# A fused attention and feed-forward kernel on 8 cores: mask additions, probability turns, query projection and the start of the long stage in another order and in other banks

## The chip, the cores and the metric

The program runs on the 8 cores of one Trainium2 chip. Each core gets one of the two batches (4 cores each) and computes the final rows of one quarter of it. The cores do not talk to each other. The time is the device time of the slowest core, in microseconds.

## What is computed

Four blocks with residual sums follow each other on `x` of shape (2, 1024, 128), all in float32, each behind a layer norm:

```python
x = x + attn_a(layernorm(x))   # 16 heads of 64, relative keys, band |i-j| <= 16
x = x + ffn(layernorm(x))      # r * (relu(k)^2 @ W_v), mixed with the row before
x = x + attn_b(layernorm(x))   # 16 heads of 8
x = x + ffn(layernorm(x))
```

In the second attention numerator and denominator are summed apart, and every pair of rows has its own quotient, so no sum over keys can be pulled out:

```python
q = elu(q) + 1;  k = elu(k) + 1
attn_num   = einsum('bhid,bhjd->bhij', rope(q), rope(k))
attn_denom = einsum('bhid,bhjd->bhij', q, k)
out = einsum('bhij,bhjd->bhid', attn_num / attn_denom, v)
```

## The kernel before

Every engine has a program of its own, written out by hand; semaphores alone order them. Nothing is reordered by a scheduler, so an instruction that waits holds everything behind it on its engine. PE is TensorE, DVE is VectorE, ACT is ScalarE, POOL is GpSimd and SP is the DMA queue. PSUM has 8 banks.

**First attention (to about 118 us).** The 1024 rows are handled as two chunks `c` of 512. In each, 8 pairs of heads `p` run through a pipeline: PE projects queries and keys (`proj`, L654 and L658), computes the window's scores (`scores`, L675), DVE adds the relative logits and takes the maximum (`add_relative`, L1339 and L1343), POOL subtracts it (`sub_max`, L452), ACT takes the exponential (`exp_s`, L1063), DVE sums and inverts (`total`, L1348 and L1351), POOL scales (`norm`, L457), PE turns the probabilities (`turn_probs`, L689) and ACT copies them out (`evac_probs`, L1067). The relative logits of the window come back from memory as `rm`; to them the band's mask is added, one row block and one half of the heads at a time (`add_mask`, L447 on POOL and L1293 on DVE). The second half of the heads in chunk 0 needs four such additions, two on each engine, before pair 4.

Beside this the four row blocks of chunk 1 get their relative logits (`relative(4)` to `relative(7)`, L623, banks from `R_LATE`), and `value_weights` multiplies W_v by W_o into banks 3 and 4, which ACT empties (L1072, semaphore `wvo_ev`). After pair 7, `weigh_values` (L711) and `values_out` (L721) make the output of the chunk.

**First feed-forward and the rows of the second attention (to about 155 us).** They go in three units of 4, 2 and 2 blocks of rows, the first inside chunk 1. `stay_warm` (L592) issues matmuls on zeros between them. A core needs queries for its own 257 rows only. The kernel is the same on all cores, so DVE picks them out of the turned rows `x3` with four flags `mine` (`select_queries`, L1470 and L1473, one flag per quarter), and PE multiplies the picked rows by two weight matrices (`project_queries`, L794) into banks 0 and 1.

**Long stage (155 to 219 us).** Heads are taken in 4 quads of 4 and keys in 8 blocks: 32 steps `s`. A step is `den(s)` on PE (L921, four denominators of 128x257, three into banks 4 to 6 and one into bank 7 or 0), `log(s)` and `inverse(s)` on ACT for three of them (L1207, L1212), `divide(s)` on DVE for the fourth (L1557), and `z(s)` on PE (L960), which multiplies the quotients by features of rotated key and value. `den(s)` waits for `log(s-1)`, since banks 4 to 6 exist once. The features of a quad are made by POOL (`features`, L481), double buffered. ACT copies a finished quad's sums out (L1217), POOL multiplies them by the rotated queries (`gather`, L535) and PE projects them (`output`, L967). The rotated queries pass through memory: SP stores them (L411) and loads them spread (L415). POOL also picks the core's own rows for the last residual (`select_rows`, L503 to L513).

**Last feed-forward (219 us to the end).** `last_outputs` (L941) closes three banks; DVE takes the statistics (L1572), ACT the root, DVE normalises (L1581), PE turns (L993) behind 16 of the zero matmuls of `WARM_END`.

The order around the change on PE, before:

```python
            t.wait_ge(mq_first, 1)
            den(0)
            stay_warm(idle_late, WARM_DEN[0], DVE_BANKS[1])
            den(1)
            t.wait_ge(qp_swap, 1)
            stay_warm(idle_late, WARM_DEN[1], Z_BANKS[0])
            t.wait_ge(b_v, len(UNITS))
            for s in range(STEPS_B):
                if s + 2 < STEPS_B:
                    den(s + 2)
                z(s)
                if s == 0:
                    turn_keys(2)
```

## Time and profile before

| What | Value |
|---|---|
| median of 3 runs | 233.71 us (233.49 to 234.3) |
| the profiled execution, slowest core | 233.71 us |
| its span, core 0 (slowest) | 231.9 us |
| spans of the 8 cores | 230.5 to 231.9 us |
| outside the span | 1.8 us |
| PE busy | 213.9 us, 92% |
| DVE busy | 156.1 us, 67% |
| ACT busy | 134.7 us, 58% |
| POOL busy | 102.2 us, 44% |
| PE's granted clock | 1.00 on core 0 over the span |

The profile is of one execution of the program; its own time equals the median. Busy time of an engine is summed over stages with different limits. Starts are from the span's start on the core named, core 0 if none is. A releaser in brackets, as in `[0.89 <-ACT wvo L1072]`, is what ended the idle time in front of a row. A row of several instructions has their common span as its time; ends of matmuls are modelled, so a row of PE can reach a little into the next one.

### The profile page before, as it was taken

The page shows a single profiled execution, that of the slowest core. Times are in us where ns is not written, and L with a number is a line of the kernel's source. Part 1 is how long each engine was busy: PE and PEld are TensorE (multiplying, and loading weights), DVE is VectorE, ACT ScalarE, POOL GpSimd, SP SyncE. Part 2 cuts the span into 40 slices and gives each one's busy share as a digit, 9 for nine tenths or more (in the row PEclk, how much of TensorE's full clock was granted, in tenths as well). Part 3 has the DMA queues.
Part 4 walks back from the last instruction along what each step waited for, and adds up shares of the span by engine and source line. Part 5 has one row for each costly group of instructions (what it writes and reads, how often), then busy time and mean ns, then how long its engine had stood idle before and what let it go on. Part 6 is the DMA issues. An engine that isn't in the chain of part 4 may idle for free.

```text
span 231.9 us, 5040 instructions; the slowest of 8 cores (230.5 to 231.9 us)
## 1 busy us (share of the span) xinstructions
PE 213.9 (92%) x2017; PEld 145.1 (63%) x2020; DVE 156.1 (67%) x270; ACT 134.7 (58%) x228; POOL 102.2 (44%) x130
## 2 busy tenths in 40 slices
PE   7979999779989999999989997998999979999994
PEld 3754667556879976767789995554444434444652
DVE  5853759892511168889845546969999878898433
ACT  2316586466611138997832243539999788898212
POOL 4103059879078014555600900174997996020000
PEclk9999999999999999999999999999999999999999
DMA  5868699934997000000000000000060000000000
GB/s 155 245 186 216 150 288 262 176 96 147 220 205 111 3 0 3 0 3 0 4 3 0 0 3 1 0 0 3 23 175 9 1 0 3 0 3 0 3 0 23
DMA packets 12694, 15.77 MB, mean 68 GB/s; under 512 B 864, under 2 KB 9600, under 8 KB 12288
## 3 DMA queue, kind: packets, MB, share of 16 engines
q1 hardware_dynamic: 12672, 15.46, 28.3%
q8 instruction: 16, 0.26, 0.5%
q14 instruction: 6, 0.05, 0.1%
HBM read 12.49 MB, written 2.97 MB: 67 GB/s over the span
## 4 chain that ended last, share of the span: by engine, by line
PE 63%; POOL 10%; DVE 9%; ACT 8%; issue 4%; SPq 3%; DMA 3%; DVEq 0%; POOLq 0%; ACTq 0%
PE ps L721 13%; PE ps L711 7%; PE ps L658 6%; PE ps L654 6%; PE ps L960 5%; PE ps L675 4%; PE ps L921 3%; PE ps L623 3%; PE ps L592 3%; PE ps L689 2%; SPq L415 2%; ACT arena L1207 2%; DMA xw<-rotated 1%; ACT kt L1056 1%; POOL pt L481 1%
## 5 line engine op out<-in xcount | busy, mean ns | idle before, releaser
L1557 DVE RECIPROCAL arena<-ps 128x257 f32<-128x257 f32 x32 | 54.5, 1753 | 5.4 <-PE ps L921 5.4
L960 PE MATMUL ps<-arena,pt 128*64 128x257 f32 x256 | 34.6, 392 | 1.6 <-POOL pt L481 1.6
L721 PE MATMUL ps<-wvo,arena 128*128 128x128 f32 x256 | 30.8, 277 | 1.1 <-issue 1.1
L452 POOL TENSOR_TENSOR sm<-sm,mx 128x512 f32<-128x512 f32 x16 | 16.7, 1044 | 31.8 <-DVE mx L1343 31.5
L721 PEld LDWEIGHTS ps<-wvo,arena 128*128 128x128 f32 x256 | 29.4, 192 | 2.0 <-issue 1.3
L1207 ACT ACTIVATE arena<-ps 128x771 f32<-128x771 f32 x32 | 26.0, 812 | 6.6 <-PE ps L921 6.6
L1212 ACT ACTIVATE arena<-arena 128x771 f32<-128x771 f32 x32 | 27.1, 847 | 0.8
L960 PEld LDWEIGHTS ps<-arena,pt 128*64 128x64 f32 x256 | 15.7, 136 | 16.6 <-issue 11.3
L1356 DVE COPY arena<-ps 128x512 f32<-128x512 f32 x16 | 10.9, 685 | 19.7 <-PE ps L711 19.7
L921 PE MATMUL ps<-xw,kbuf 32*128 32x257 f32 x256 | 22.9, 427 | 1.2 <-ACT arena L1207 1.2
L447 POOL TENSOR_TENSOR rm<-rm,mask 128x512 f32<-128x512 f32 x12 | 13.5, 1149 | 22.2 <-DMA rm<-relative 22.2
L711 PE MATMUL ps<-pt,xw 64*128 64x128 f32 x256 | 17.7, 282 | 1.0 <-ACT pt L1067 0.7
L921 PEld LDWEIGHTS ps<-xw,kbuf 32*128 32x128 f32 x256 | 10.0, 183 | 13.6 <-ACT arena L1207 10.0
L658 PEld LDWEIGHTS ps<-xT,band 128*128 128x128 f32 x64 | 11.7, 190 | 10.6 <-issue 4.5
L654 PE MATMUL ps<-xT,band 128*128 128x512 f32 x32 | 17.5, 628 | 0.8 <-ACT xT L1038 0.8
L481 POOL TENSOR_TENSOR pt<-late 128x512 f32<-128x512 f32 (+2 forms) x24 | 17.8, 773 | 0.5 <-POOL late L474 0.2
L658 PE MATMUL ps<-xT,band 128*128 128x272 f32 x64 | 17.7, 399 | 0.2
L711 PEld LDWEIGHTS ps<-pt,xw 64*128 64x128 f32 x256 | 15.4, 187 | 3.3 <-issue 1.7
L1077 ACT COPY arena<-ps 128x512 f32<-128x512 f32 x16 | 9.4, 586 | 13.9 <-PE ps L711 13.8
L468 POOL TENSOR_TENSOR late<-kbuf,rest_in 128x256 f32<-128x256 f32 (+1 forms) x3 | 2.7, 913 | 27.7 <-DVE kbuf L1463 27.7
L1056 ACT COPY kt<-ps 64x544 f32<-64x544 f32 x22 | 13.3, 606 | 2.4 <-PE ps L658 2.1
L1339 DVE TENSOR_TENSOR sm<-ps,rm 128x512 f32<-128x512 f32 x16 | 10.8, 674 | 5.0 <-PE ps L675 3.9
(192 smaller groups left out, 356.5 us busy)
## 6 DMA issues: line engine op xcount, KB each, us to landing
rm<-relative SPq DMA_DIRECT2D x12, 256.0 KB, 6.0
xw<-normalised SPq DMA_DIRECT2D x4, 512.0 KB, 11.8
relative<-fbuf SPq DMA_DIRECT2D x6, 264.0 KB, 2.6
rest_in<-in_rest SPq DMA_DIRECT2D x1, 1543.5 KB, 16.1
band<-in_band SPq DMA_DIRECT2D x1, 1028.0 KB, 9.2
xw<-rotated SPq DMA_DIRECT2D x8, 128.5 KB, 3.0
rm<-relative SPq DMA_DIRECT2D x8, 128.0 KB, 3.5
arena<-in_value SPq DMA_DIRECT2D x1, 1024.0 KB, 11.7
```

Of the source, the lines that this page charges most:

```text
L452: g.tensor_tensor(sm[:, n % 2], sm[:, n % 2], over_window, ALU.subtract).then_inc(sub_done, 1)
L481: ins_ = g.tensor_tensor(wf[:, quad % 2, r, first:first + n], rk[:, first:first + n, at].unsqueeze(3).broadcast_to([P, n, DB, DB]), v_tok[ ...
L654: t.matmul(ps[:, 0, :], wq[:, p * P:(p + 1) * P], xT[:, HALO + c * CH:HALO + (c + 1) * CH], start=True, stop=True).then_inc(q_ps, 1)
L658: mm = t.matmul(ps[:, 1 + k, 0:KH], wk[:, p * P:(p + 1) * P], xT[:, c * CH + k * KH:c * CH + (k + 1) * KH], start=True, stop=True)
L711: mm = t.matmul(ps[:, STEP_BANKS[c][v % 2] + par, w * P:(w + 1) * P].rearrange("p (g t) -> p g t", t=SUB), xwin[rows, c, win, :], pt[rows, ...
L721: mm = t.matmul(ps[:, Y_BANKS[c * 2 + k // 2], (k % 2) * P:(k % 2 + 1) * P], zh[:, h, k * P:(k + 1) * P], wvo[:, h, :], start=(h == 0), st ...
L921: mm = t.matmul(ps[:, bank, 0:NQ], kT[rows, jb * P:(jb + 1) * P], mq[rows, quad, :], start=True, stop=True)
L960: mm = t.matmul(ps[h * D:(h + 1) * D, Z_BANKS[pair], 0:NQ], wf[:, quad % 2, r, jb].rearrange("p a d -> p (a d)"), r_buf[:, jb, r, :], star ...
L1056: ins_ = a.copy(kt_bufs[buf][rows, par, :].rearrange("p (a t) -> p a t", a=2), ps[rows, 1:3, 0:KH])
L1207: a.activation(r_buf[:, jb, 0:ACT_ROWS, :], ps[:, ACT_BANK:ACT_BANK + ACT_ROWS, 0:NQ], ACT.Ln).then_inc(ln_done, 1)
L1212: a.activation(v, v, ACT.Exp, scale=-1.0).then_inc(r_act, 1)
L1557: d.reciprocal(r_buf[:, s % BLK, ACT_ROWS, :], ps[:, DVE_BANKS[s % 2], 0:NQ]).then_inc(r_dve, 1)
```

## The change

1. **Masks of chunk 0.** The two additions on DVE and the two on POOL for the second half of the heads come one pair earlier.
2. **Banks and waits at the end of chunk 0.** `relative(4)` goes to banks 0 and 1, which the projections have left, and no longer waits for `wvo_ev`; `relative(5)` goes to banks 3 and 4 and does. `relative(7)` waits for two evacuations instead of one. The turn of pair 5 goes to bank 2 instead of 7.
3. **Flagged query weights.** POOL multiplies both weight matrices by each of the four flags (8 operations of 128x128, into the space of `rm`, after chunk 1's probabilities). PE then projects all four quarters of `x3` into the same two banks (5 and 6) and lets them add up: six matmuls take the place of 12 zero matmuls, the last two stand where `project_queries` stood. DVE's four `select_queries` are gone. Two more zero matmuls go in front of the last two.
4. **The long stage's first steps.** `den(0)` also waits for `qp_swap`, since banks 5 and 6 must be empty. `z(0)` and `z(1)` come ahead of `den(2)` and `den(3)`, `turn_keys(2)` after `z(2)`; three zero matmuls go. ACT takes `inverse(0)` and `inverse(1)` at once, and the small exponentials and the copy of the keys later. DVE divides twice before `elu_one(2)`.
5. **Third quad.** POOL makes its features ahead of `select_rows`.
6. **Split statistics.** `last_outputs` signals each of the three banks, and DVE takes each one's statistics when it is closed.

```diff
-R_LATE = {4: 3, 5: 0, 6: 5, 7: 3}
+R_LATE = {4: 0, 5: 3, 6: 5, 7: 3}
-TURN_BANKS = {NC * NP_ - 2: 2}
+TURN_BANKS = {NP_ - 3: 2, NC * NP_ - 2: 2}
-WARM_TAIL = (6, 2, 12, 4, 3)
-WARM_DEN = (3, 3)
+WARM_TAIL = (6, 2, 0, 2, 3)
+QUERY_BANKS = (5, 6)
+WARM_DEN = (3,)
...
@@ gpsimd (and the same for 0 and 2 on vector)
-                    if (c, p) == (0, 2):
+                    if (c, p) == (0, 1):
                         g.wait_ge(rm_in[2], 64)
                         add_mask(1, 1)
-                    if (c, p) == (0, 3):
+                    if (c, p) == (0, 2):
                         add_mask(3, 1)
...
+            g.wait_ge(s_added, NC * NP_)
+            for quarter in range(QUARTERS):
+                for k, w in enumerate((R["wqkv"][:, 0:E], R["wq_swap"])):
+                    ins_ = g.tensor_scalar(own_w[:, quarter, k], w, R["mine"][:, quarter:quarter + 1], None, ALU.mult)
+            ins_.then_inc(own_w_done, 1)
             rotation(0)
...
                 gather(pair)
+                if pair % 2 and pair // 2 + 2 < QUADS:
+                    features(pair // 2 + 2, 0, BLK)
                 if pair == 1:
                     select_rows()
-                if pair % 2 and pair // 2 + 2 < QUADS:
-                    features(pair // 2 + 2, 0, BLK)
...
@@ tensor
-            def project_queries():
-                t.wait_ge(x3_sel, QUARTERS)
-                for k, w in enumerate((R["wqkv"][:, 0:E], R["wq_swap"])):
-                    t.matmul(ps[:, k, 0:NQ], w, x3q, start=True, stop=True).then_inc(qp_ps, 1)
+            def project_queries(quarter):
+                for k in range(2):
+                    mm = t.matmul(ps[:, QUERY_BANKS[k], 0:NQ], own_w[:, quarter, k, :], x3[:, quarter * OWN:quarter * OWN + NQ],
+                                  start=(quarter == 0), stop=(quarter == QUARTERS - 1))
+                    if quarter == QUARTERS - 1:
+                        mm.then_inc(qp_ps, 1)
...
+                        relative(CB)
                         t.wait_ge(wvo_ev, 4)
-                        relative(CB)
                         relative(CB + 1)
...
-                    t.wait_ge(r_ev, HALVES * CB + 1)
+                    t.wait_ge(r_ev, HALVES * CB + 2)
                     relative(CB + 3)
                     turn_probs(c, NP_ - 2)
-                    t.wait_ge(r_ev, HALVES * CB + 2)
+                    t.wait_ge(pt_ev, NP_ - 2)
                     proj(1, 0)
...
+            t.wait_ge(own_w_done, 1)
+            for quarter in range(QUARTERS - 1):
+                project_queries(quarter)
...
-            project_queries()
+            t.wait_ge(b_tev, len(UNITS))
+            project_queries(QUARTERS - 1)
...
-                if s + 2 < STEPS_B:
+                if s < 2:
+                    z(s)
+                if s + 2 < STEPS_B:
                     den(s + 2)
-                z(s)
-                if s == 0:
+                if s >= 2:
+                    z(s)
+                if s == 2:
                     turn_keys(2)
...
@@ scalar
             log(0)
+            inverse(0)
+            log(1)
+            inverse(1)
             exp_neg(2)
-            log(1)
-            inverse(0)
+            log(2)
             exp_query(1)
-            inverse(1)
-            log(2)
-            keep_keys(2)
             inverse(2)
             for s in range(3, STEPS_B):
                 log(s)
+                if s == 4:
+                    keep_keys(2)
...
@@ vector
-            for quarter in range(QUARTERS - 1):
-                select_queries(quarter)
...
-            select_queries(QUARTERS - 1)
...
             divide(0)
+            divide(1)
             elu_one(2)
-            for s in range(1, STEPS_B):
+            for s in range(2, STEPS_B):
...
-            d.wait_ge(x4_ps, 1)
             for k in range(QSEL):
+                d.wait_ge(x4_ps, k + 1)
                 ins_ = d.bn_stats(stat[:, k, :], x4[:, k, :])
```

POOL in chunk 0, from the subtractions of pairs 0 and 1 (L452, now L455) on; `rm` gets the mask (L447, now L450), `rec_done` belongs to the scaling (L457, now L460). Before:

```order
L452 TENSOR_TENSOR sm<-sm,mx 128x512 [waits mx_done] x2
L457 TENSOR_TENSOR pr<-pr,rtot 128x512 [waits rec_done]
L452 TENSOR_TENSOR sm<-sm,mx 128x512 [waits mx_done]
L447 TENSOR_TENSOR rm<-rm,mask 128x512 [waits rm_in2]
L457 TENSOR_TENSOR pr<-pr,rtot 128x512 [waits rec_done]
L452 TENSOR_TENSOR sm<-sm,mx 128x512 [waits mx_done]
L447 TENSOR_TENSOR rm<-rm,mask 128x512
L457 TENSOR_TENSOR x<-x,rtot 128x512 [waits rec_done]
```

Now:

```order
L455 TENSOR_TENSOR sm<-sm,mx 128x512 [waits mx_done] x2
L450 TENSOR_TENSOR rm<-rm,mask 128x512 [waits rm_in2]
L460 TENSOR_TENSOR pr<-pr,rtot 128x512 [waits rec_done]
L455 TENSOR_TENSOR sm<-sm,mx 128x512 [waits mx_done]
L450 TENSOR_TENSOR rm<-rm,mask 128x512
L460 TENSOR_TENSOR pr<-pr,rtot 128x512 [waits rec_done]
L455 TENSOR_TENSOR sm<-sm,mx 128x512 [waits mx_done]
L460 TENSOR_TENSOR x<-x,rtot 128x512 [waits rec_done]
```

Both mask additions stand one pass earlier: the first ahead of the first scaling, the second ahead of the second.

PE at the end of chunk 0, behind the scores of pair 7 (the rows of `kbuf,xT` are the relative logits, those of `ident` the turns of pairs 4 and 5). Before:

```order
L623 MATMUL ps<-kbuf,xT 128x264 [waits wvo_ev]
L623 MATMUL ps<-kbuf,xT 128x264 x3
L689 MATMUL ps<-ident,pr 128x128 [waits pt_ev,norm_done]
L689 MATMUL ps<-ident,pr 128x128 x3
L689 MATMUL ps<-ident,x 128x128 [waits pt_ev,norm_done]
L689 MATMUL ps<-ident,x 128x128 x3
L623 MATMUL ps<-kbuf,xT 128x264 [waits s_added]
```

Now:

```order
L631 MATMUL ps<-kbuf,xT 128x264 x2
L631 MATMUL ps<-kbuf,xT 128x264 [waits wvo_ev]
L631 MATMUL ps<-kbuf,xT 128x264
L697 MATMUL ps<-ident,pr 128x128 [waits pt_ev,norm_done]
L697 MATMUL ps<-ident,pr 128x128 x3
L697 MATMUL ps<-ident,x 128x128 [waits k_ev,norm_done]
L697 MATMUL ps<-ident,x 128x128 x3
L631 MATMUL ps<-kbuf,xT 128x264 [waits s_added]
```

The first relative logits lost their wait, and the turn of pair 5 waits for `k_ev` instead of `pt_ev`.

PE at the start of the long stage, from `den(0)` on; L921 (now L936) is `den`, L960 (now L976) is `z`. Before:

```order
L921 MATMUL ps<-xw,kbuf 128x257 [waits key_kept,mq_first]
L921 MATMUL ps<-xw,kbuf 128x257 x3
L592 MATMUL ps<-mask 128x512 x3
L921 MATMUL ps<-xw,kbuf 128x257 [waits key_kept,ln_done]
L921 MATMUL ps<-xw,kbuf 128x257 x3
L592 MATMUL ps<-mask 128x512 [waits qp_swap]
L592 MATMUL ps<-mask 128x512 x2
L921 MATMUL ps<-xw,kbuf 128x257 [waits r_dve,key_kept,ln_done,b_v]
L921 MATMUL ps<-xw,kbuf 128x257 x3
L960 MATMUL ps<-arena,pt 64x257 [waits wf_done,r_dve,r_act]
L960 MATMUL ps<-arena,pt 64x257 x3
```

Now:

```order
L936 MATMUL ps<-xw,kbuf 128x257 [waits key_kept,qp_swap,mq_first]
L936 MATMUL ps<-xw,kbuf 128x257 x3
L600 MATMUL ps<-mask 128x512 x3
L936 MATMUL ps<-xw,kbuf 128x257 [waits key_kept,ln_done]
L936 MATMUL ps<-xw,kbuf 128x257 x3
L976 MATMUL ps<-arena,pt 64x257 [waits r_dve,wf_done,r_act,b_v]
L976 MATMUL ps<-arena,pt 64x257 x3
L936 MATMUL ps<-xw,kbuf 128x257 [waits key_kept,r_dve,ln_done]
L936 MATMUL ps<-xw,kbuf 128x257 x3
L976 MATMUL ps<-arena,pt 64x257 [waits wf_done,r_dve,r_act]
L976 MATMUL ps<-arena,pt 64x257 x3
```

A `z` stands behind `den(1)` and behind `den(2)`; before, the first `z` came behind `den(2)`.

## Rows read from the trace of the kernel before

**Rows 1.** The page: busy time of each engine.

```profile
PE 213.9 (92%) x2017; PEld 145.1 (63%) x2020; DVE 156.1 (67%) x270; ACT 134.7 (58%) x228; POOL 102.2 (44%) x130
```

**Rows 2.** Span and granted clock of a core.

```profile
core 4: 231.3 us, clock 0.999
```

**Rows 3.** The chain that ended last: start us, us, what.

```profile
176.62 1.23 POOL xq L503
...
185.49 2.26 POOL pt L481 x3
...
220.71 3.40 PE ps L592 x15
```

**Rows 4.** Timeline of the first chunk, core 0: start us, us, engine line, idle before.

```profile
35.04 1.04 POOL L452 TENSOR_TENSOR sm<-sm,mx 128x512 f32<-128x512 f32 x1 [0.94 <-DVE mx L1343]
...
41.18 0.69 DVE L1339 TENSOR_TENSOR sm<-ps,rm 128x512 f32<-128x512 f32 x1 [1.07 <-POOL rm L447]
...
42.10 0.66 PE L689 MATMUL ps<-ident,x 128*128 128x128 f32 x4 [1.35 <-POOL x L457]
...
45.61 1.08 PE L675 MATMUL ps<-late 128*32 128x128 f32 x32
...
47.58 2.05 PE L623 MATMUL ps<-kbuf,xT 128*128 128x264 f32 x8 [0.89 <-ACT wvo L1072]
...
53.51 1.02 PE L654 MATMUL ps<-xT,band 128*128 128x512 f32 x2
...
59.36 5.24 PE L711 MATMUL ps<-pt,xw 64*128 64x128 f32 x80 [0.32 <-ACT kt L1056]
```

**Rows 5.** Line L372's transfers issued in the window 23.5 to 26 us, core 0.

```profile
L372 SPq DMA_DIRECT2D rm<-relative x4: 303/432/433, 23.8 to 25.1; - x4
...
DMA to landing us min/median/max: 3.7/4.9/7.8
```

**Rows 6.** Who waited for whom: us in total, times, longest us.

```profile
POOL late L468 <- DVE kbuf L1463: 27.7, 2, 15.8
```

**Rows 7.** Timeline, line L1392 beside a POOL operation (86.05) and alone (115.95), and what follows.

```profile
86.05 1.82 DVE L1392 TENSOR_SCALAR fbuf<-fbuf,mv,rstd 128x128 f32<-128x128 f32 x4
...
115.95 1.10 DVE L1392 TENSOR_SCALAR fbuf<-x_tok,mv,rstd 128x128 f32<-128x128 f32 x4
...
117.76 0.69 DVE L1356 COPY arena<-ps 128x512 f32<-128x512 f32 x1 [0.71 <-PE ps L711]
...
119.03 3.74 PE L721 MATMUL ps<-wvo,arena 128*128 128x128 f32 x32
```

**Rows 8.** Timeline of the queries, core 0.

```profile
151.43 0.37 ACT L1120 COPY x<-ps 128x256 f32<-128x256 f32 x1 [0.77 <-PE ps L770]
...
152.43 1.13 PE L794 MATMUL ps<-qt,rest_in 128*128 128x257 f32 x4 [0.18 <-DVE qt L1473]
...
155.17 0.72 PE L921 MATMUL ps<-xw,kbuf 32*128 32x257 f32 x8
```

**Rows 9.** Timeline of the long stage's first steps, core 0.

```profile
156.21 1.75 DVE L1557 RECIPROCAL arena<-ps 128x257 f32<-128x257 f32 x1
...
164.28 0.71 PE L921 MATMUL ps<-xw,kbuf 32*128 32x257 f32 x8
...
164.93 1.09 PE L960 MATMUL ps<-arena,pt 128*64 128x257 f32 x8
...
165.05 0.81 ACT L1207 ACTIVATE arena<-ps 128x771 f32<-128x771 f32 x1
```

**Rows 10.** Timeline: TensorE at the second quad's start and at the third's, core 0.

```profile
174.60 0.72 PE L921 MATMUL ps<-xw,kbuf 32*128 32x257 f32 x8 [0.25 <-ACT arena L1207]
...
189.85 1.09 PE L960 MATMUL ps<-arena,pt 128*64 128x257 f32 x8 [1.62 <-POOL pt L481]
```

**Rows 11.** Timeline: TensorE at the third quad's start, core 4.

```profile
189.25 1.09 PE L960 MATMUL ps<-arena,pt 128*64 128x257 f32 x8 [0.69 <-ACT arena L1212]
```

**Rows 12.** Timeline: the statistics of the last three banks, core 0.

```profile
220.70 0.69 DVE L1572 BATCH_NORM_STATS2 stat<-ps 128x6 f32<-128x128 f32 x3 [1.26 <-PE ps L941]
```

More of the change, by code:

```diff
@@ L254, in program @@
         r_buf = arena[:].rearrange("p (k h t) -> p k h t", k=BLK, h=ROWG)
+        own_w = rm[:].rearrange("p k a w h -> p (k a w h)")[:, 0:QUARTERS * 2 * E].rearrange("p (i a e) -> p i a e", i=QUARTERS, a=2)
         sm_flat = sm[:].rearrange("p a k w h -> p (a k w h)")
@@ L316, in program @@
             "wf_done den_a den_d ln_done r_act r_dve z_ps z_ev g_done g_last o_ps o_ev")
-        x4_ps, out_stored = sems("x4_ps out_stored")
+        x4_ps, out_stored, own_w_done = sems("x4_ps out_stored own_w_done")
         LAST = len(UNITS) + 1
@@ L681, in turn_probs @@
                 t.wait_ge(norm_done, n + 1)
-                if n == NC * NP_ - 1:
+                if n - 1 in TURN_BANKS:
                     t.wait_ge(pt_ev, n - 1)
                 elif n in TURN_BANKS:
-                    t.wait_ge(k_ev, NC * NP_)
+                    t.wait_ge(k_ev, (c + 1) * NP_)
                 else:
@@ L941, in last_outputs @@
                         mm = t.matmul(x4[:, k, :], g_pad[:, p % 2, k * P:(k + 1) * P], wout[:, p, :], start=False, stop=(p == NP_ - 1))
-                mm.then_inc(x4_ps, 1)
+                        if p == NP_ - 1:
+                            mm.then_inc(x4_ps, 1)
             def z(s):
@@ L969, in _ @@
             t.wait_ge(mq_first, 1)
+            t.wait_ge(qp_swap, 1)
             den(0)
@@ L972, in _ @@
             den(1)
-            t.wait_ge(qp_swap, 1)
-            stay_warm(idle_late, WARM_DEN[1], Z_BANKS[0])
             t.wait_ge(b_v, len(UNITS))
             for s in range(STEPS_B):
+                if s < 2:
+                    z(s)
                 if s + 2 < STEPS_B:
                     den(s + 2)
-                z(s)
-                if s == 0:
+                if s >= 2:
+                    z(s)
+                if s == 2:
                     turn_keys(2)
@@ L1201, in _ @@
             a.wait_ge(qp_ps, 2)
-            a.activation(q_elu[:, 1, :], ps[:, 1, 0:NQ], ACT.Identity, bias=R["bq"][:, 1:2]).then_inc(qp_swap, 1)
+            a.activation(q_elu[:, 1, :], ps[:, QUERY_BANKS[1], 0:NQ], ACT.Identity, bias=R["bq"][:, 1:2]).then_inc(qp_swap, 1)
             def log(s):
@@ L1463, in elu_one @@
                 d.scalar_tensor_tensor(kf[:, at], kf[:, at], 0.0, kneg[:, at], ALU.max, ALU.add).then_inc(b_elu, 1)
-            def select_queries(quarter):
-                mine = R["mine"][:, quarter:quarter + 1]
-                src = x3[:, quarter * OWN:quarter * OWN + NQ]
-                if quarter == 0:
-                    d.tensor_scalar(x3q, src, mine, None, ALU.mult).then_inc(x3_sel, 1)
-                else:
-                    d.wait_ge(x3_sel, quarter)
-                    d.scalar_tensor_tensor(x3q, src, mine, x3q, ALU.mult, ALU.add).then_inc(x3_sel, 1)
             for c in range(NC):
@@ L1488, in _ @@
                         total(c, p - 1)
-                    if (c, p) == (0, 2):
+                    if (c, p) == (0, 1):
                         d.wait_ge(rm_in[2], 64)
                         add_mask(0, 1)
-                    if (c, p) == (0, 3):
+                    if (c, p) == (0, 2):
                         add_mask(2, 1)
@@ L1530, in _ @@
             norm_mid(1)
-            d.wait_ge(b_tev, 2)
-            for quarter in range(QUARTERS - 1):
-                select_queries(quarter)
             square_relu(flat(f_k[:, unit_rows(2)[2]]), ps[:, UNIT_BANKS[2][1], 0:UNITS[2][1] * P], len(UNITS))
@@ L1541, in _ @@
             norm_mid(2)
-            d.wait_ge(b_tev, 3)
-            select_queries(QUARTERS - 1)
             for dst, bound, signal in ((q_neg, ALU.min, qp_neg), (q_elu, ALU.max, qp_pos)):
                 d.wait_ge(qp_ps, 1)
-                d.tensor_scalar(dst[:, 0, :], ps[:, 0, 0:NQ], R["bq"][:, 0:1], 0.0, ALU.add, bound).then_inc(signal, 1)
+                d.tensor_scalar(dst[:, 0, :], ps[:, QUERY_BANKS[0], 0:NQ], R["bq"][:, 0:1], 0.0, ALU.add, bound).then_inc(signal, 1)
             d.wait_ge(qp_pos, 1)
```

## The prediction

> **What bounds the kernel now.** I read the page first. TensorE is busy 92% of the span and no other engine over 67% [rows 1], so a gain has to come out of the 18 us in which TensorE waits, or out of its own work. Then the cores: the slowest one has 231.9 us, core 4 has 231.3 us [rows 2], so a gain that only the slowest core has is worth little. The chain that ended last says where TensorE waits for others. It is mostly TensorE, but in the long stage it leaves it for 13 us: it goes through POOL's `select_rows` from 176.62 us and through POOL's `features` at 185.49 us, and near the end it goes through 15 zero matmuls [rows 3]. Last the timeline of the first chunk, where TensorE waits 1.35 us for a scaling of POOL at 42.10 us and 0.89 us for ACT's copies at 47.58 us [rows 4].
>
> **Sum against one execution.** The profiled execution took 233.71 us, which is also the median; 1.81 us of it lie outside the span of 231.9 us. I sum on core 0 and then ask which core is slowest.
>
> **Masks, gain 0.9 us.** In front of POOL's scaling of pair 2, which TensorE waits for at 42.10 us, POOL runs the same operations in the old order and in the new. In the old one it stood idle for 0.94 us before the subtraction at 35.04 us [rows 4]; in the new one a mask addition fills that hole, and the scaling ends 0.9 us earlier. On both engines the addition now blocks what is queued behind it until the windows are there: on DVE `add_relative(2)`, on POOL the first scaling. The last of the four transfers was issued at 25.1 us and the slowest took 7.8 us, so the data are there at 32.9 us [rows 5]. POOL wants them at 35.04 - 0.94 - 1.04 = 33.06 us. That is 0.15 us to spare, and every microsecond more costs up to one. DVE's wait of 1.07 us for POOL's mask at 41.18 us [rows 4] goes too; next there is DVE's own work, a little later on this path than POOL's. Bounds: nothing, and 0.94 + 0.5.
>
> **End of chunk 0, gain 1.4 us.** From the scores of pair 7 at 45.61 us to the next projection at 53.51 us are 7.90 us [rows 4]. TensorE's work in it: scores 1.0 us, four relative blocks at about 0.95 us each (two of them are the row of 2.05 us), three turns at 0.6 us: 6.7 us. So 1.2 us are waits: 0.89 us for `wvo_ev`, the rest for bank 7 and for `r_ev`. Each is met in the new order. The block in front of the `wvo_ev` wait covers it, the turn of pair 5 has a bank of its own, and `relative(7)` waits for an evacuation of DVE that then comes about 1 us ahead of it. ACT's small wait before pair 7 gives another 0.2 us. Bounds: 0 if one wait takes the place of another, 1.4 us since no more is waited. What follows to 59.36 us is the same projection, turn and key copy, which move along. From there to 83 us TensorE runs without a break over work that depends on ACT and DVE only step by step, and late masks and windows of chunk 1 are ready some 10 us before pair 0 asks for them. So both gains, 2.3 us together, reach the long stage.
>
> **Flagged weights, nothing.** POOL gets 8 operations of 128x128. I bound one by the operation of 128x512 that took 1.04 us [rows 4], 8.3 us in all. They lie in a wait of POOL of 27.7 - 15.8 = 11.9 us for the first unit's keys [rows 6], so they are free, though with that cover gone they would hold `rotation(0)`. On DVE they meet L1392: four operations took 1.10 us alone and 1.82 us beside a POOL operation [rows 7]. With 0.72 us more they end at 117.77 us, where DVE's next copy started at 117.76 us anyway. The Trainium skill, "SBUF — State Buffer", section on who interferes with whom, is harsher: the later one of two operations that want the shared ports stands still until the other is finished. That speaks against putting eight POOL operations beside this line, and it is the third rival below.
>
> **Query projection, gain 0.57 us.** Two matmuls took 1.13 us [rows 8], so six take at most 3.4 us, where 12 zero matmuls at 3.40/15 us [rows 3] took 2.7 us. Behind them TensorE idles 0.7 us for the turned rows, so they cost nothing. At the end the flags are no longer on the path: ACT's copy ends at 151.80 us, the projection started at 152.43 us after DVE's pick [rows 8], and now it can start at 151.86 us. DVE's three earlier picks ended when TensorE's product for the next DVE operation did; removing them gives nothing. Bounds 0.4 and 0.7 us.
>
> **First steps of the long stage, loss 0.6 us.** I count from the start T of `den(0)` (155.17 us). Before, `den(5)` started at T+9.11 [rows 8, 9], and `den(7)` two steps of 1.67 us later, at T+12.44. A step is 0.65 us for `den` and 1.02 us for `z` (164.28, 164.93, 165.95). Now `z(0)` comes first, and it needs `divide(0)`, which ends at 156.21 + 1.75 = T+2.79 [rows 9]. So `z(0)` starts at T+2.84, `den(2)` at T+3.86, `z(1)` at T+4.51, `den(3)` at T+5.53. Then `den(4)` stands directly behind `den(3)` and needs `log(3)`, which ends 0.77 + 0.81 us after that start, and behind `inverse(2)` 0.09 us later: T+7.26. TensorE idles 1.0 us there. `z(2)`, `turn_keys(2)`, `den(5)` at T+9.2. The copy of the keys waits for that turn and stands in front of `inverse(4)` and `log(5)`, so `den(6)` slips by another 0.5 us to T+11.4, and `den(7)` starts at T+13.08. That is 0.64 us later than before, and eats the 0.57 us. Bounds: 0, and one whole step of 1.67 us.
>
> **Third quad, gain 1.37 us on core 0.** At the second quad TensorE waited 0.25 us behind ACT's copies, at the third 1.62 us for the features [rows 10]. `select_rows` takes 185.49 - 176.62 = 8.9 us [rows 3] and now comes behind the features, which are then ready near 182 us, 6 us early. Late next are `gather(2)`, near 191 us and asked for at 195 us, and `features(3)`, 6 us before its quad. The query exponential that POOL waits for comes 1.5 us later from T, which eats into these reserves but not through. On core 4 the same wait was 0.69 us [rows 11], so its gain is 0.44 us.
>
> **Split statistics, nothing.** Two of three statistics of 0.23 us leave DVE's path [rows 12], but TensorE's turn stood behind the zero matmuls: their row ends at 220.71 + 3.40 = 224.11 us, and they are on the chain [rows 3]. Their number is unchanged.
>
> Core 0: 231.9 - 0.9 - 1.4 - 0.57 + 0.64 - 1.37 = 228.3 us. Core 4: 231.3 - 2.3 - 0.57 + 0.64 - 0.44 = 228.6 us, now the slowest. With 1.81 us outside: **230.4 us**, chance 0.60.
>
> **The rivals.**
> 1. At the end of chunk 0 one wait takes the place of another: `relative(7)` waits for two evacuations, and DVE reaches them late. For it speaks that DVE is the engine on which chunk 0's pairs queue. Without 1.2 us of the gain: 231.6 us, chance 0.14.
> 2. Both chunk 0 gains are given back before 155 us, in a later wait for a transfer or in the idle 1 us that TensorE has near 68 us. Against it, TensorE has no wait for a transfer there. 230.4 + 2.3 = 232.7 us, chance 0.10.
> 3. The flagged weights hold all four operations of L1392: 4 x 0.72 = 2.9 us. DVE's copy then starts at 117.05 + 2.9 = 119.95 us and ends at 120.6 us, where `values_out` started at 119.03 us [rows 7]: 1.6 us lost, 232.0 us, chance 0.07. It is what the skill's page would make of it; four single waits in sequence are not seen here.
> 4. The statistics count after all, because the zero matmuls do not hold TensorE: 0.46 us less, 229.9 us, chance 0.05.
> 5. Slower: the windows for the masks land late. Both engines then stand in front of them one pair earlier, and with them the whole pipeline of chunk 0. It decides from a landing 3.5 us later than 32.9 us. Were they to take twice the slowest one's 7.8 us [rows 5], they would land at 40.7 us, 7.6 us after POOL wants them: 230.4 + 7.6 = 238.0 us. The four landings seen, of 3.7 to 7.8 us, speak against it. Chance 0.04.
>
> **How the numbers follow.** 0.3% (0.7 us) is about what a measurement of this kernel can tell from no change, so faster means below 233.0 us. The forecast and rivals 1, 3 and 4 lie below it, and rival 2 in part. Faster 0.88, same 0.08, slower 0.04. The range goes from 229.4 us (upper bounds of the mask and query gains, no loss in the first steps) to 232.4 us, which holds rivals 1 and 3 and, with half of its gain back, part of rival 2.
>
> **What would show it.** The scores of pair 7 near 44.5 us and `weigh_values` near 57.1 us instead of 59.36 us. No wait of DVE for POOL's mask, and none of TensorE for ACT's L1072. The query projection directly behind ACT's copy. `den(7)` 13.1 us behind `den(0)`, with 1 us of idle TensorE in front of `den(4)`. No wait for POOL at the third quad on any core, and the zero matmuls still in front of the last turn. I am wrong if `weigh_values` starts later than 58.5 us, if POOL or DVE waits for the windows before pair 2, or if the first steps end earlier than before.

## The result, and the profile after

The changed kernel takes 230.83 us (median of 4 runs, 230.38 to 234.23) against 233.6 us (232.94 to 234.3): 0.9875 of the time, 95% interval 0.9836 to 0.9913. The profiled execution took 230.86 us. The forecast was 230.4 us. A second comparison gave 0.9878 (0.9836 to 0.992). Now and then an execution of any kernel here is slower as a whole, as the one of 234.23 us was, and the ratios leave such ones out.

On the page of the changed kernel, TensorE is as busy as before in microseconds [rows 1], so the gain came out of its waits:

```profile
span 229.0 us, 5036 instructions; the slowest of 8 cores (227.4 to 229.0 us)
...
PE 213.6 (93%) x2015; PEld 146.0 (64%) x2015; DVE 154.6 (68%) x266; ACT 134.8 (59%) x228; POOL 106.8 (47%) x138
```

The spans of the cores, with the granted clock. Core 0 went from 231.9 to 227.4 us, core 4 from 231.3 to 227.8 us [rows 2], and the slowest is now core 3, which had 231.4 us:

```profile
core 0: 227.4 us, clock 0.997
...
core 3: 229.0 us, clock 0.998
core 4: 227.8 us, clock 0.999
```

**Chunk 0.** The timeline of TensorE on core 0, for [rows 4]:

```profile
42.30 0.63 PE L697 MATMUL ps<-ident,x 128*128 128x128 f32 x4 [1.60 <-ACT pt L1085]
...
45.55 1.08 PE L683 MATMUL ps<-late 128*32 128x128 f32 x32
46.56 2.05 PE L631 MATMUL ps<-kbuf,xT 128*128 128x264 f32 x8
...
51.61 1.02 PE L662 MATMUL ps<-xT,band 128*128 128x512 f32 x2
...
55.98 1.16 PE L719 MATMUL ps<-pt,xw 64*128 64x128 f32 x16
57.46 1.80 PE L719 MATMUL ps<-pt,xw 64*128 64x128 f32 x27 [0.31 <-ACT kt L1074]
```

The reader should see two things. The turn of pair 2 is not earlier (42.10 us before), its wait is longer (1.35 us before), and the releaser is now ACT. And from there on no wait is left up to 57.46 us, where 59.36 us stood before. The scores of pair 7, forecast near 44.5 us, start at 45.55 us (45.61 us before), so nearly all of the gain lies behind them. ACT's own timeline shows what held it:

```profile
40.01 0.70 ACT L1081 ACTIVATE pr<-sm 128x512 f32<-128x512 f32 x1 [2.07 <-POOL sm L455]
40.62 1.05 ACT L1090 COPY wvo<-ps 128x512 f32<-128x512 f32 x2
41.56 0.59 ACT L1085 COPY pt<-ps 128x512 f32<-128x512 f32 x1
```

Before, the copy of pair 1's turned probabilities and POOL's scaling of pair 2 stood like this, and the scaling now:

```profile
41.02 1.03 POOL L457 TENSOR_TENSOR x<-x,rtot 128x512 f32<-128x512 f32 x1
41.15 0.59 ACT L1067 COPY pt<-ps 128x512 f32<-128x512 f32 x1
```

```profile
39.94 1.04 POOL L460 TENSOR_TENSOR x<-x,rtot 128x512 f32<-128x512 f32 x1
```

So POOL's scaling does end earlier, at 40.98 us instead of 42.05 us; 0.10 us of that is the earlier start of the whole chunk. ACT's copy ended at 41.74 us before, 0.31 us ahead of the scaling, and ends at 42.15 us now. That copy (L1085) stands behind two copies of value weights (L1090), and these behind an exponential that waited 2.07 us for POOL, whose subtraction comes behind the moved mask addition.

**Long stage.** TensorE from the query projection to the first steps, core 0, for [rows 8, 9]:

```profile
148.59 1.13 PE L802 MATMUL ps<-x,rm 128*128 128x257 f32 x4
...
151.32 0.72 PE L936 MATMUL ps<-xw,kbuf 32*128 32x257 f32 x8
...
154.36 1.09 PE L976 MATMUL ps<-arena,pt 128*64 128x257 f32 x8 [0.69 <-DVE arena L1560]
...
158.75 0.71 PE L936 MATMUL ps<-xw,kbuf 32*128 32x257 f32 x8 [0.99 <-ACT arena L1225]
```

and at the third quad, for [rows 10]; the wait for POOL is gone, on all cores, and only the one behind ACT, which the second quad has too, is left:

```profile
186.32 0.72 PE L936 MATMUL ps<-xw,kbuf 32*128 32x257 f32 x8 [0.26 <-ACT arena L1225]
```

In these two profiles a core starts up to 1 us earlier or later than another, so I compare distances between fixed points of TensorE's timeline: the turn of pair 0 (36.29 us on core 0), the first `weigh_values`, `den(0)`, and the last turn. Each is a difference of starts, and all eight cores agree within 0.03 us where only one number is given:

| distance, us | before | changed |
|---|---|---|
| turn of pair 0 to turn of pair 2 | 5.71 | 6.01 |
| turn of pair 0 to `weigh_values` | 21.50 | 19.69 |
| `weigh_values` to `den(0)` | 95.92 to 97.29, five cores 96.74 to 96.77 | 95.34 on seven cores, core 3 96.44 |
| `den(0)` to `den(7)` | 12.44 | 13.11 |
| `den(0)` to last turn | 67.85 (core 4) to 69.30 | 68.08 |
| last turn to last matmuls | 4.12 | 4.12 |

### The profile page after: what moved, and what is told of

Same layout as the page of the kernel before. It is cut to its first block, busy times and chain, and to the rows that moved or that the text cites. A ratio compares the mean times of both kernels' runs of the same rounds, so it can differ in the third digit from the quotient of the medians.

```text
span 229.0 us, 5036 instructions; the slowest of 8 cores (227.4 to 229.0 us)
## 1 busy us (share of the span) xinstructions
PE 213.6 (93%) x2015; PEld 146.0 (64%) x2015; DVE 154.6 (68%) x266; ACT 134.8 (59%) x228; POOL 106.8 (47%) x138
## 3 DMA queue, kind: packets, MB, share of 16 engines
HBM read 12.49 MB, written 2.97 MB: 67 GB/s over the span
## 4 chain that ended last, share of the span: by engine, by line
PE 71%; ACT 14%; DVE 8%; POOL 4%; issue 3%; DVEq 0%; ACTq 0%
PE ps L729 13%; PE ps L976 7%; PE ps L719 7%; PE ps L666 6%; PE ps L662 6%; PE ps L936 5%; ACT arena L1225 5%; ACT arena L1230 5%; PE ps L600 5%; PE ps L683 4%; PE ps L631 3%; PE ps L697 3%; PE ps L983 2%; ACT kt L1074 1%; POOL sm L455 1%
## 5 line engine op out<-in xcount | busy, mean ns | idle before, releaser
L976 PE MATMUL ps<-arena,pt 128*64 128x257 f32 x256 | 34.6, 392 | 0.7 <-DVE arena L1560 0.7
L455 POOL TENSOR_TENSOR sm<-sm,mx 128x512 f32<-128x512 f32 x16 | 16.7, 1044 | 31.1 <-DVE mx L1362 31.0
L976 PEld LDWEIGHTS ps<-arena,pt 128*64 128x64 f32 x256 | 15.8, 136 | 15.7 <-issue 10.8
L936 PE MATMUL ps<-xw,kbuf 32*128 32x257 f32 x256 | 22.9, 427 | 2.1 <-ACT arena L1225 1.9
L450 POOL TENSOR_TENSOR rm<-rm,mask 128x512 f32<-128x512 f32 x12 | 13.5, 1149 | 21.5 <-DMA rm<-relative 21.5
L936 PEld LDWEIGHTS ps<-xw,kbuf 32*128 32x128 f32 x256 | 10.0, 183 | 14.5 <-ACT arena L1225 11.4
```

The lines of the kernel that those rows point to most:

```text
L455: g.tensor_tensor(sm[:, n % 2], sm[:, n % 2], over_window, ALU.subtract).then_inc(sub_done, 1)
L936: mm = t.matmul(ps[:, bank, 0:NQ], kT[rows, jb * P:(jb + 1) * P], mq[rows, quad, :], start=True, stop=True)
L976: mm = t.matmul(ps[h * D:(h + 1) * D, Z_BANKS[pair], 0:NQ], wf[:, quad % 2, r, jb].rearrange("p a d -> p (a d)"), r_buf[:, jb, r, :], star ...
```

## The experiments

There were twelve, each compared with the kernel before; times are medians, and ratios are those to the kernel before. Its own median was 234.3 to 234.9 us in these comparisons and 233.6 us in the first, so the ratios can be set side by side and the times cannot. An interval of a ratio is some 0.4% either way, about 1 us. That is as much as most single edits are worth, so the times say little on one edit, while the distances repeat to 0.03 us.

### The changed kernel again

> The changed kernel itself once more, as the mark for the three others of this call: 0.9875 of the kernel before, 230.8 us. Anything within 0.3% of that is the spread of this comparison.

Measured: 0.9878 (0.9836 to 0.992). The distances are those of the table, but single cores have a late spot of their own: four came to `weigh_values` 0.06 to 0.76 us late, and five took 95.62 to 96.36 us from there to `den(0)`. On core 4 the windows for the masks landed late:

```profile
34.36 0.69 DVE L1312 TENSOR_TENSOR rm<-rm,mask 128x512 f32<-128x512 f32 x1 [1.21 <-DMA rm<-relative]
...
34.41 1.59 POOL L450 TENSOR_TENSOR rm<-rm,mask 128x512 f32<-128x512 f32 x1 [0.97 <-DMA rm<-relative]
```

Its `weigh_values` came 20.45 us behind the turn of pair 0 instead of 19.69. This is rival 5 in small: it exists, and costs 0.76 us and not 7.6. DVE waits on cores 2 and 5 too (0.23 and 0.21 us). The prediction had named such a wait as a sign that it was wrong, and the sign appeared. In the eleven profiles that have the new masks DVE waits for these windows on 8 of 88 cores, by 0.21 to 1.60 us; in the kernel before and in the profiles with the old masks it waits on none.

### Chunk 0: masks, end, and both

In e1 the masks go back on POOL, as shown, and on DVE likewise; in e2 the end of the chunk goes back, cut here to its core.

```diff
-                    if (c, p) == (0, 1):
+                    if (c, p) == (0, 2):
                         g.wait_ge(rm_in[2], 64)
                         add_mask(1, 1)
-                    if (c, p) == (0, 2):
+                    if (c, p) == (0, 3):
                         add_mask(3, 1)
```

> The changed kernel with the four late mask additions one pair later again, as before the change; all else as changed. Theory Q (ACT's queue took POOL's place): in the changed kernel the turn of pair 2 starts at 42.86 us on core 3, held 1.62 us by ACT's copy of pair 1, which stands behind the copies of the value weights; the masks can give nothing there beyond what that queue lets through, so putting them back makes weigh_values (58.01 us, the row of 32 passes; 56.54 us the first) 0 to 0.4 us later and the time 230.8 to 231.2 us. The prediction's term (0.9 us) says weigh_values 0.9 us later and 231.7 us.

```diff
-R_LATE = {4: 0, 5: 3, 6: 5, 7: 3}
+R_LATE = {4: 3, 5: 0, 6: 5, 7: 3}
-TURN_BANKS = {NP_ - 3: 2, NC * NP_ - 2: 2}
+TURN_BANKS = {NC * NP_ - 2: 2}
...
-                        relative(CB)
                         t.wait_ge(wvo_ev, 4)
+                        relative(CB)
```

> The changed kernel with the end of chunk 0 as before: the banks of the late relative blocks, the bank of pair 5's turn and the waits in front of relative(4), relative(7) and the projection. Theory Q: weigh_values moved 1.85 us in all and the masks have little share, so it goes back by 1.4 to 1.85 us and the time is 232.2 to 232.7 us. The prediction's term says 1.4 us, 232.2 us. If the two undone parts together (this run and e1) give clearly less than 1.85 us, they cover for each other.

Measured: 0.988 (0.9831 to 0.993) for e1 and 0.9908 (0.9878 to 0.9937) for e2. The distances to `weigh_values` make a table of two by two. Its waits are TensorE's on core 0, in order: turn of pair 2, turn of pair 3, `relative(4)`, turn of pair 5, `relative(7)`.

| masks | end | to `weigh_values`, us | waits, us |
|---|---|---|---|
| old | old (before) | 21.50 | 1.35, 0.19, 0.89, 0.77, 0 |
| new | old (e2) | 20.58 | 1.61, 0, 0, 0.77, 0 |
| old | new (e1) | 20.43 | 1.35, 0.19, 0, 0, 0.47 |
| new | new | 19.69 | 1.60, 0, 0, 0, 0 |

The masks alone give 0.92 us, the end alone 1.07, both 1.81. Theory Q's size for the masks, 0 to 0.4 us, falls: they are worth 0.74 us beside the new end, though nothing of it comes at the turn of pair 2. TensorE's rows of e2 show where the two overlap:

```profile
42.85 0.63 PE L697 MATMUL ps<-ident,x 128*128 128x128 f32 x4 [1.61 <-ACT pt L1085]
...
47.11 2.05 PE L631 MATMUL ps<-kbuf,xT 128*128 128x264 f32 x8
...
50.36 0.63 PE L697 MATMUL ps<-ident,x 128*128 128x128 f32 x4 [0.77 <-ACT pt L1085]
```

The relative block at 47.11 us has no wait, although it still stands behind the wait for `wvo_ev`: with the masks early, ACT has copied the value weights by then. The 0.89 us of [rows 4] went away by the masks alone, and in e1 by the order alone. It can be won only once. But e1 shows rival 1's wait in the flesh, 0.47 us of `relative(7)` for DVE, which needs the old masks to appear:

```profile
51.48 1.16 PE L631 MATMUL ps<-kbuf,xT 128*128 128x264 f32 x4 [0.47 <-DVE fbuf L1307]
```

So the two edits overlap by the 0.89 us and help each other by these 0.47 us. In the waits of the table the masks alone take 0.82 us, the end alone 1.19, and both 1.60, which is 0.41 less than the sum; in the distances only 0.18 us are lost (0.92 + 1.07 against 1.81).

### ACT's order at the turn of pair 2

```diff
-                    if c == 0 and p in FOLD_AT:
-                        evac_value_weights(FOLD_AT.index(p))
...
                     if p >= 3:
                         evac_probs(c, p - 3)
+                    if c == 0 and p in FOLD_AT:
+                        evac_value_weights(FOLD_AT.index(p))
```

> The changed kernel with ACT's copies of the value weights behind the copy of the turned probabilities instead of ahead of it, for pairs 1 and 3 of chunk 0. Theory Q: the copy of pair 1 starts at 41.25 us instead of 42.12, the turn of pair 2 at 41.9 us instead of 42.86 and weigh_values 0.9 us earlier; time 229.9 us. Rival D: DVE's queue binds next (it waits only 0.22 and 0.45 us for the scores of pairs 6 and 7), so that weigh_values comes 0.2 to 0.67 us earlier and the time is 230.2 to 230.6 us. Rival V: the value weights come late now and hold the second group or the block at 47.1 us: no gain.

> As e7 (ACT copies the turned probabilities before the value weights), and the late mask additions one pair later as before the change. In e7 the turn of pair 2 starts 5.04 us behind the turn of pair 0, in the changed kernel 6.01 us, in the kernel before 5.71 us. Theory (with ACT's queue out of the way, POOL is the holder at this turn, and the masks count at the place where the prediction put them): the turn of pair 2 comes 5.7 us behind that of pair 0, held by POOL, and weigh_values 20.4 us behind it as in e1 (e7: 18.8 us). Rival (masks and ACT's order are independent): 5.0 us and 19.5 us.

Measured: e7 0.9832 (0.9784 to 0.9879), e8 0.9871 (0.9831 to 0.9912). The turn of pair 2 comes 5.04 us behind that of pair 0 in e7 and 5.72 us in e8; `weigh_values` 18.8 us (median) and 20.44 us. TensorE in e7, then in e8:

```profile
42.11 0.63 PE L697 MATMUL ps<-ident,x 128*128 128x128 f32 x4 [0.63 <-ACT pt L1085]
```

```profile
42.69 0.66 PE L697 MATMUL ps<-ident,x 128*128 128x128 f32 x4 [1.36 <-POOL x L460]
```

So the turn has two holders. With the old masks POOL holds it, and ACT's order changes nothing (20.44 us against 20.43 in e1). With the new masks ACT's queue holds it, and its order is worth 0.89 us. With ACT out of the way the masks are worth 1.64 us. The rival of independence, 5.0 and 19.5 us, falls; so do D and V, since nearly all of the 0.97 us at the turn reached `weigh_values`.

### The query projection

The edit puts DVE's four picks back in place of the eight scalings of POOL, and the two matmuls on the picked rows in place of the eight on flagged weights (12 and 4 zero matmuls around, as before).

> The changed kernel with the queries picked by DVE again instead of the flagged weights (12 and 4 zero matmuls in front, as before), still in the new banks. Theory: from weigh_values to den(0) the changed kernel takes 95.34 us on an undisturbed core; here 95.9 us, the 0.58 us of the prediction's term; L1411 then takes 1.10 us instead of 1.16. Rival: nothing changes, because the wait of den(0) for the second projection is what holds it: 95.4 us.

Measured: 0.9861 (0.9812 to 0.991). `weigh_values` to `den(0)` takes 95.91 us (median) against 95.34: 0.57 us, and the projection waits for DVE again, by 0.17 us, as it did before by 0.18 us [rows 8]:

```profile
149.73 1.13 PE L797 MATMUL ps<-qt,rest_in 128*128 128x257 f32 x4 [0.17 <-DVE qt L1480]
```

L1411 took 1.11 us here; in the changed kernel 1.11 or 1.16 us, by core. There it lies wholly inside POOL's eight scalings. Core 3 of the changed kernel, POOL and then DVE:

```profile
113.51 4.78 POOL L568 TENSOR_SCALAR rm<-rest_in 128x128 f32<-128x128 f32 x8
```

```profile
114.34 1.16 DVE L1411 TENSOR_SCALAR fbuf<-x_tok,mv,rstd 128x128 f32<-128x128 f32 x4
```

### The long stage: first steps and features

```diff
             for s in range(STEPS_B):
-                if s < 2:
-                    z(s)
                 if s + 2 < STEPS_B:
                     den(s + 2)
-                if s >= 2:
-                    z(s)
-                if s == 2:
+                z(s)
+                if s == 0:
                     turn_keys(2)
```

That is e4, with ACT's and DVE's order of before to match. In e3 POOL's `features` go behind `select_rows` again; e10 has both.

> The changed kernel with the first steps of the long stage in the order of before (den(s+2) ahead of z(s) from the start, keys turned after z(0), ACT and DVE in their old order, three zero matmuls behind den(1)); the wait for the second query projection stays ahead of den(0). If my sum is right that the new order costs 0.64 us: den(7) starts 12.44 us behind den(0) instead of 13.11, and the time is 230.2 us, faster than the changed kernel. Rival: with the query's waits now ahead of den(0) the old order has lost its cover and is no better, den(7) at 13.0 us or later, 230.8 us or more.

> The changed kernel with features(2) behind select_rows again. The waits at the third quad come back core by core, as they were before the change (0.44 us over a plain step on core 4 to 1.89 us on core 7). Spans of the changed kernel plus these waits: core 3 229.0 + 0.9, core 7 228.1 + 1.9, core 0 227.4 + 1.4. The slowest core is then 3 or 7 near 230 us and the time 1.0 us up, 231.8 us. Rival (the wait was hidden by something else, so that another follows): under 0.4 us, 231.2 us or less.

> The changed kernel with both the first steps of the long stage (e4) and the place of the features (e3) as before. In e3 the waits at the third quad were 1.73 to 3.22 us, 1.0 to 1.5 us longer than in the kernel before. Theory: the new first steps start POOL's chain of the second quad later, so that with the old ones the waits are 0.7 to 1.9 us again (median 1.0) and the last turn comes 67.9 to 68.8 us behind den(0), against 70.0 to 70.6 us in e3: time 231.3 us, ratio 0.990. Rival: the waits depend on the features' place alone, 1.7 to 2.7 us, last turn 69.5 us or more behind den(0).

| | `den(7)` - `den(0)`, us | waits at third quad, us | last turn - `den(0)`, us, median | ratio |
|---|---|---|---|---|
| before | 12.44 | 0.69 to 2.14 | 68.27 | 1 |
| changed | 13.11 | 0.26 (ACT) | 68.08 | 0.9875 |
| e4 | 12.45 | none for POOL | 67.43 | 0.9803 (0.9761 to 0.9846) |
| e3 | 13.11 | 1.73 to 3.22 | 69.97 | 1.0006 (0.9973 to 1.0039) |
| e10 | 12.45 | 0.66 to 2.47 | 68.69 | 0.9917 (0.9882 to 0.9951) |

e4: the new first steps cost 0.65 us, the forecast's 0.64. Without them the kernel is faster in the trace by just that; the ratio moved by 0.72 points (1.7 us), more than the trace explains; the two intervals overlap, so the rest need not be real. e3: the features' place, taken back beside the new first steps, costs much more than the 1.0 us I expected, 1.9 us in the median distance and 3.0 us of time (1.31 points). The waits are 1.0 us longer in the middle than those of before. e10: with the old first steps they are shorter again, between the two expectations (median of the eight 1.54 us; e3 2.15; before 1.11), and on seven cores the last turn's distance is where the theory put it.

POOL's own timeline tells where the excess comes from. Its work for the third quad hangs on a chain that starts with the query exponential and passes a wait for the rotated queries. The start of the chain, before, in the changed kernel (both core 0), and the wait for the transfer on core 5 of e10:

```profile
159.57 0.74 POOL L522 TENSOR_TENSOR pr<-pr,sm 128x257 f32<-128x257 f32 x1 [3.31 <-ACT sm L1198]
```

```profile
157.41 0.73 POOL L525 TENSOR_TENSOR pr<-pr,sm 128x257 f32<-128x257 f32 x1 [5.00 <-ACT sm L1216]
```

```profile
172.60 1.42 POOL L538 TENSOR_TENSOR kt<-kt,xw 128x257 f32<-128x257 f32 x2 [2.12 <-DMA xw<-rotated]
```

Counted from `den(0)`, the chain starts at 4.40 us before and in e10, and at 6.09 us in the changed kernel and in e3, on all cores: 1.69 us later, while TensorE's own steps come only 0.67 us later. The new first steps therefore lengthen the wait at the third quad by 1.0 us, the whole excess of e3 over the kernel before, and this second price is what the features' move covers. The spread from core to core is POOL's wait for the rotated queries, 0.30 to 2.12 us in e10: cores 0 of e10 and 4 of the kernel before, both with 0.34 us, have the same wait of 0.69 us at the third quad. Its median was 0.73 us before, 0.78 in e3 and 1.17 in e10, so the 0.4 us by which e10 lies above the kernel before are that transfer's, and not the edit's.

The other part of e3's loss is the clock. All 12 executions of e3 have at least one core with a mean granted clock of 0.990 or less, 9 of 12 of e10 have one below 0.994, 2 of 10 of the changed kernel, and 24 of 51 of the kernel before (of the executions whose clocks are on record beside the experiments). So the old wait cost the kernel before something that its profile, where every core has 0.999 or 1.000, does not show: in one set of 23 executions the 10 with such a core have a median of 235.3 us and the 13 others 233.8 us. Where in those executions the clock was low is not recorded. Core 6 of e3 in stretches: us, busy us of each engine, granted clock:

```profile
186.00:190.00 4.00, 1.13 (x6) 0.84 (x8) 1.51 (x1) 1.71 (x3) 4.00 (x6) 0.78 0.01 4
190.00:194.00 4.00, 4.00 (x24) 1.44 (x21) 1.77 (x1) 1.66 (x2) 3.76 (x4) 0.50 0.00 0
194.00:198.00 4.00, 4.00 (x33) 1.95 (x34) 2.81 (x2) 2.79 (x4) 0.00 (x0) 0.87 0.00 0
```

and its timeline, where eight matmuls take 1.98 us that take 1.09 at full clock:

```profile
188.87 1.98 PE L976 MATMUL ps<-arena,pt 128*64 128x257 f32 x8 [3.22 <-POOL pt L484]
```

The wait adds 3.22 - 0.25 = 2.97 us to 68.08, but the last turn came 73.87 us behind `den(0)`: 2.8 us more, with no other wait up to 198 us and the lower clock in between.

### The end: zero matmuls and split statistics

e5 has `WARM_END = (2, 10, 3, 3)` instead of `(2, 14, 3, 3)`; e6 is e5 with one signal behind all three blocks and DVE's wait ahead of the three statistics.

> The changed kernel with 12 zero matmuls instead of 16 in front of the last turn. They took 3.62 us for 16, 0.226 us each; in the changed kernel the turn starts at 221.06 us behind them and its rows are ready at 220.2 us. Theory: with four fewer the turn starts at 220.2 to 220.3 us, 0.75 to 0.85 us earlier, and the time is 230.0 us. Rival: the shorter stretch lets the granted clock fall in the tail, and what is won is given back: 230.8 us or more.

> As e5 (12 zero matmuls), but the statistics wait for all three blocks with one signal, as before the change. Theory: without the zero matmuls in the way the split counts, two statistics of 0.23 us: the turn starts 0.4 us later than in e5 and the time is 230.4 us. Rival (the split gives nothing here either, since the blocks' ends come at once): the same as e5 within 0.1 us in the trace.

Measured: e5 0.9831 (0.9793 to 0.9869), e6 0.9847 (0.9802 to 0.9893). The last turn comes 67.25 us behind `den(0)` in e5 and 67.65 us in e6, 68.08 us in the changed kernel; what follows takes 4.17 us instead of 4.12. So four zero matmuls were worth 0.83 - 0.05 = 0.78 us, the clock of the profiled execution did not fall ahead of the turn (two of the five others have a core with 0.990 or 0.991, and where is not recorded), and only in their absence do the split statistics count, by 0.40 us. The turn in e6 waits for DVE's last scaling, in e5 there is no wait that the row shows:

```profile
219.59 0.55 PE L1010 MATMUL ps<-ident,fbuf 128*128 128x128 f32 x3 [0.27 <-DVE fbuf L1584]
```

### A version that beats both

e11 is the changed kernel with e4, e5 and e7 together.

> The changed kernel with e4 (old first steps), e5 (12 zero matmuls) and e7 (probabilities first) together. From the traces they give 0.65, 0.77 and 0.9 us, 2.3 us if they add up: 228.5 us, ratio 0.978. Rival: they share a wait or a core with a late start decides, and less than 1.2 us comes through: ratio 0.983 or more.

Measured: 229.53 us beside 234.91 us of the kernel before, ratio 0.9752 (0.971 to 0.9794), against 0.9875 of the changed kernel. The distances add up: 18.78 us to `weigh_values` on four cores (19.69; the four others lie at 18.87 to 19.98 us, among them two that wait for the windows), 66.59 us to the last turn (68.08) and 4.17 behind it, 0.91 + 1.49 - 0.05 = 2.35 us. The time gained 1.23 points, 2.9 us, 1 us either way. The rival, less than 1.2 us, falls.

## Why the forecast of 230.4 us came out, and where its steps did not

**Masks: the size held, the place and the mechanism did not.** The 0.9 us were to come at the turn of pair 2, as the time by which POOL's scaling ends earlier. The scaling does end 0.97 us earlier, counted from the turn of pair 0, but the turn of pair 2 came 0.30 us later. The step that failed is that POOL alone holds it: ACT's copy, one queue further, became the holder, behind work that POOL's moved mask addition had delayed. The trace of before had ACT's copy 0.31 us ahead of POOL's scaling, so even unmoved it would have let through only a third. The gain came behind the turn, as ACT and DVE then ran ahead of TensorE: 0.92 us alone. That the sum still has the right size for this term is luck.

**End of chunk 0: over-sized.** I added 1.4 us of waits to the masks' 0.9, and the sum was 1.81 us and not 2.3. Of the 0.5 us, 0.33 are the term's own: alone the end gives 1.07 us. The waits were read too small, 1.2 us instead of 0.89 and, at the turn of pair 5, 0.77 us:

```profile
50.83 0.63 PE L689 MATMUL ps<-ident,x 128*128 128x128 f32 x4 [0.77 <-ACT pt L1067]
```

But without the masks 0.47 us come back in front of `relative(7)`, which I had put at nothing. The other 0.18 us are the overlap with the masks: the 0.89 us for the value weights were in both terms, and the masks pay for part of it by taking the 0.47 us away. I had costed each term on the trace of before, and never asked which of its waits the first edit takes away from the second. Rival 1 named the right wait (`relative(7)` for DVE), at 1.2 us; in the changed kernel it stays hidden, by the masks.

**Flagged weights: nothing, as said.** The Trainium skill, "SBUF — State Buffer", section on who interferes with whom, would have the later of two operations on the shared ports stand still until the other ends. Rival 3's reading of it, a full stop for each of the four operations, falls: they took 1.11 or 1.16 us inside 4.78 us of POOL's, against 1.11 us without them. A stop of the first one alone is not excluded by this trace: on core 3 it took 0.44 us instead of 0.34 and ended 0.08 us behind the POOL operation that had begun ahead of it, and the next POOL operation took 0.73 us instead of 0.60. The slowdown to 1.82 us of [rows 7] stood beside another operation of POOL and had another source on DVE, and which of the two matters was not tried.

**Query projection: 0.57 us, measured 0.57** (e9). **First steps: loss 0.64 us, measured 0.65** (e4), with the idle 1 us in front of `den(4)` as forecast. That is its price on TensorE's own steps alone; the second one, at the third quad, I did not see.

**Third quad: right against the trace of before, short as the price of the part.** On core 0 the distance from `den(0)` to the last turn went from 68.78 to 68.08 us, the forecast's -1.37 + 0.64 within 0.03; on core 4 from 67.85 to 68.08, +0.20 forecast. But I had written that the later start of POOL's work (1.5 us, measured 1.69) "eats into these reserves but not through", and not that with the features in their old place it would have lengthened the old wait by 1.0 us. And I had put the clock behind that wait at nothing, since no core of the profile of before showed a low one; the executions named above say that it was not nothing. Taken alone in the changed kernel, the part is worth 1.9 us in the median distance.

**Split statistics: nothing**, and shown to be the zero matmuls' doing (e5, e6); rival 4 falls.

**The slowest core.** I forecast 228.6 us on core 4. Core 4 has 227.8, core 3 has 229.0. Core 4's turn of pair 0 came 0.5 us earlier (36.73 us, before 37.25), its chunk 0 gave 0.5 us less than forecast, and from `weigh_values` to `den(0)` it won 0.8 us that no term of mine has. That last part lies with a stall of TensorE without any releaser near 68 us, which I mentioned only as idle time in rival 2. Before, six cores had it (0.57 us, core 0 1.12); after, only core 3. TensorE's rows on core 3 of the changed kernel:

```profile
65.74 0.83 PE L729 MATMUL ps<-wvo,arena 128*128 128x128 f32 x6
67.41 0.71 PE L729 MATMUL ps<-wvo,arena 128*128 128x128 f32 x4 [0.84 <-issue]
```

It moves from run to run: from `weigh_values` to `den(0)`, the same kernel took 95.33 to 96.36 us when profiled again, with 95.62, 95.89 and 96.20 us on cores in between. The longest of all profiles, 1.67 us on core 7 of e10, goes with a distance of 97.30 us. What causes it stays open. It is worth 1.1 us on core 3 here, and so the total of 230.4 us owes part of its closeness to errors that cancel: 0.5 us too much from chunk 0, and on the other side cores without the stall and a slowest core with it. Rival 2 falls: nothing of the 1.81 us was given back before `den(0)`.

## What to carry to other kernels

Terms of a sum that lie on one path are not independent: before adding two, take the waits that the first removes out of the list of the second, look for a wait that one makes and the other removes, and try each alone and both. A part that looks like a gain can be mostly the cover for the price of another one, as the features' move was for the first steps. When a holder of a wait is moved away, follow every queue that feeds the same wait, with what the move delays there; the next one was 0.3 us behind here, and the trace of before showed it. Filler work that keeps an engine busy in front of a wait hides any gain behind it, so recount it each time the wait gets shorter: here four zero matmuls were worth more here than the split that they hid.

## What I had not expected of the hardware

A wait of TensorE can cost more than its length, by the lower of its two clock levels afterwards, but it need not. At the third quad, 3.22 us of idle time were followed by a granted clock of 0.50, the 1.2 GHz level, and a further loss of 2.8 us (e3, core 6); on core 5 of e10 an idle time of 2.47 us was followed by the same clock:

```profile
187.24 1.09 PE L976 MATMUL ps<-arena,pt 128*64 128x257 f32 x8 [2.47 <-POOL pt L484]
188.26 0.95 PE L936 MATMUL ps<-xw,kbuf 32*128 32x257 f32 x8
189.14 1.98 PE L976 MATMUL ps<-arena,pt 128*64 128x257 f32 x8
```

It cost 71.22 - (67.43 + 2.47 - 0.25) = 1.57 us. Yet on core 0 of e3 an idle time of 2.75 us was followed by the full clock, and by nothing lost (68.08 + 2.50 = 70.58 us). The same happened near the turn of pair 2 on single cores: core 6 of e7, where a stall of 1.25 us followed the turn and the clock was 0.57 from 44 to 46 us, lost 3.2 us against its neighbours up to `weigh_values`, the stall included, and core 4 of e6 lost 2.1 us. A kernel's time is that of its slowest core, so one such core in eight sets it; the profiles of four of the twelve experiments (e3, e6, e7, e10) have one.
